# Sums by source: four one-hots on ScalarE in place of two on VectorE and two on GpSimd, and all loads on SyncE

### What is the reference?

```python
def _L0_gnn_ref(x, edge_index, edge_attr, ...):
    past, future = (edge_index[0], edge_index[1])      # src, dst
    x_p = x[past]
    x_f = x[future]
    flow_fwd = jnp.concatenate([x_f, x_p, edge_attr], axis=1)
    flow_bwd = jnp.concatenate([x_p, x_f, edge_attr], axis=1)
    flow_total_in = jnp.concatenate([flow_fwd, flow_bwd], axis=0)
    flow_processed = _mlp(flow_total_in, Wf1, bf1, Wf2, bf2)
    dest = jnp.concatenate([future, past], axis=0)
    flow_total = jax.ops.segment_sum(flow_processed, dest, num_segments=x.shape[0])
    return _mlp(flow_total, Wn1, bn1, Wn2, bn2)

def reference(x, src, dst, edge_attr_16, ...):
    h = jnp.maximum(_layernorm(x), 0.0)
    x = x + _L0_gnn_ref(h, edge_index, edge_attr_16, ...)
    h = jnp.maximum(_layernorm(x), 0.0)
    x = x + segment_sum(h[dst], src)
    return x
```

### Which lines change?

ScalarE makes all four one-hots of a group: four activations write |key - n| into a new buffer `away`, one for each tile, and one more makes relu(1 - away) of all four at once, which is 1 where the key equals n and 0 elsewhere. The keys come from `pairs` by a small copy for each window (`act_row`). GpSimd makes none, and VectorE only adds; TensorE waits for VectorE's adds out of a bank before it writes there again, where the one-hots gave that order before. The records have four windows of buffers instead of two, and SyncE issues all their loads.

```diff
-SC = 2
+SC = 4
...
-        src_row = sb("src_row", [P, SC, W])
+        act_row = sb("act_row", [P, 2, W])
+        away = sb("away", [P, U, P])
...
+        srec_in, hot_own = sems("srec_in", 2 * R), sem("act_hot_own")
+        ld_srec = [(ld_sd[r], ld_ea[r], srec_in[r], srec_in[R + r]) for r in range(R)]
...
 SyncE, load_records:
-                    for r in range(R // 2):
+                    for r in range(SP_LOADS):
...
 GpSimd:
-            def src_one_hots(i, first, last):
-                for w in range(SC):
-                    pool.wait_ge(src_rows_ready, i * SC + w + 1)
-                    nc.gpsimd.tensor_copy(src_row[:, w, :], pairs[:, bass.ds((i * SC + w) * W, W), 0]).then_inc(src_row_copied, 1)
...
-                        for u in POOL_HOT:
-                            ins = nc.gpsimd.tensor_scalar(s_oh[r][:, u, :], iota128[:, :], src_row[:, w, r * U + u:r * U + u + 1], None, ALU.is_equal)
-                        ins.then_inc(phot_ready, 1)
-            rounds_of(pool, NI // SC, src_one_hots)
...
 ScalarE:
-            def record_indices(i, first, last):
+            def record_indices(i, w):
+                for r in range(R):
+                    act.wait_ge(ld_srec[r][w], LD_BASE[w] + 16 * U * (i + 1))
+                    act.sem_inc(act_tick, 1)
+                    nc.scalar.copy(pairs[:, bass.ds((i * SC + w) * W + r * U, U), :],
+                                   srec[w][:, r * U:(r + 1) * U, HID + 1:REC].bitcast(I32)).then_inc(pair_ready, 1)
+
+            hots = Chain(act, hot_own, act_tick)
+
+            def src_one_hots(i, first, last):
+                hots.n, hots.base = 0, i * SC * (R + 1)
                 for w in range(SC):
+                    if w < SC - 1:
+                        record_indices(i, w + 1)
+                    elif not last:
+                        record_indices(i + 1, 0)
+                    act.wait_ge(src_rows_ready, i * SC + w + 1)
+                    act.sem_inc(act_tick, 1)
+                    hots.step(nc.scalar.activation(act_row[:, w % 2, :], pairs[:, bass.ds((i * SC + w) * W, W), 0], ACT.Copy))
                     for r in range(R):
-                        act.wait_ge(ld_srec[r][w], 16 * U * (i + 1))
-                        act.sem_inc(act_tick, 1)
-                        nc.scalar.copy(pairs[:, bass.ds((i * SC + w) * W + r * U, U), :],
-                                       srec[w][:, r * U:(r + 1) * U, HID + 1:REC].bitcast(I32)).then_inc(pair_ready, 1)
-                    if w > 0:
-                        if not last:
-                            load_records(i + 1, w - 1, False)
-                    elif not first:
-                        load_records(i, SC - 1, False)
+                        if not (first and w == 0):
+                            act.wait_ge(ssum_ready, (i * SC + w) * R + r + 1 - R)
+                            act.sem_inc(act_tick, 1)
+                        if not (first and w == 0 and r == 0):
+                            act.wait_ge(soh_ready, (i * SC + w) * R + r)
+                            act.sem_inc(act_tick, 1)
+                        for u in range(U):
+                            ins = nc.scalar.activation(away[:, u, :], iota128[:, :], ACT.Abs, bias=act_row[:, w % 2, r * U + u:r * U + u + 1], scale=-1.0)
+                        hots.step(ins)
+                        nc.scalar.activation(s_oh[r][:, :, :], away[:, :, :], ACT.Relu, bias=ones[:, 0:1], scale=-1.0).then_inc(soh_ready, 1)
+                        if r >= SP_LOADS:
...
 TensorE, sum_records:
-                        pe.wait_ge(phot_ready, v)
-                        pe.sem_inc(pe_tick, 1)
+                        if not (first and w == 0):
+                            pe.wait_ge(acc_done, NI * R + v - R)
+                            pe.sem_inc(pe_tick, 1)
...
 VectorE, records_summed:
-                        rows_ = src_rows(*window) if window and later == 0 else None
+                        if window and later == 0:
+                            rows_ = src_rows(*window)
+                            schain.wait(rows_)
+                            dve.sem_inc(src_rows_ready, 1)
                         for u in range(U):
                             if added is not None:
                                 schain.wait(added)
+                                if u == 0:
+                                    dve.sem_inc(acc_done, 1)
                             if u == 0:
                                 dve.wait_ge(ssum_ready, v)
                             added = schain.link(add_step(srcT, at[r * U:(r + 1) * U], s_bank[r][0:ACC, :], P, u))
-                            if window and u in DVE_HOT:
-                                if u == 0 and rows_ is not None:
-                                    schain.wait(rows_)
-                                    dve.sem_inc(src_rows_ready, 1)
-                                src_row_one_hot(*window, later, u)
...
-DVE_HOT, POOL_HOT = (0, 2), (1, 3)
+SP_LOADS = 4
+LD_BASE = (16 * U * NI, 16 * U * NI, 0, 0)
```

More of the change, by code:

```diff
@@ L280, in build @@
         consts = sem("consts")
-        pool_own, dve_own, act_own = sem("pool_own"), sem("dve_own"), sem("act_own")
+        pool_own, dve_own = sem("pool_own"), sem("dve_own")
         rearranged = sem("rearranged")
@@ L304, in build @@
         dve_d = sem("dve_d")
-        ld_srec = [sems(f"ld_srec{r}_", SC) for r in range(R)]
-        src_row_copied = sem("src_row_copied")
-        src_rows_ready, phot_ready = sem("src_rows_ready"), sem("phot_ready")
+        srec_in, hot_own = sems("srec_in", 2 * R), sem("act_hot_own")
+        ld_srec = [(ld_sd[r], ld_ea[r], srec_in[r], srec_in[R + r]) for r in range(R)]
+        src_rows_ready = sem("src_rows_ready")
         pair_ready, soh_ready, ssum_ready, dve_s = sem("pair_ready"), sem("soh_ready"), sem("ssum_ready"), sem("dve_s")
@@ L644, in _ @@
             nc.gpsimd.memset(srcT[:, NBP // 2:NBP, :], 0.0).then_inc(srcT_zeroed, 1)
-            def src_one_hots(i, first, last):
-                for w in range(SC):
-                    pool.wait_ge(src_rows_ready, i * SC + w + 1)
-                    pool.sem_inc(pool_tick, 1)
-                    nc.gpsimd.tensor_copy(src_row[:, w, :], pairs[:, bass.ds((i * SC + w) * W, W), 0]).then_inc(src_row_copied, 1)
[L651 to L656, removed]
-                        for u in POOL_HOT:
-                            ins = nc.gpsimd.tensor_scalar(s_oh[r][:, u, :], iota128[:, :], src_row[:, w, r * U + u:r * U + u + 1], None, ALU.is_equal)
-                        ins.then_inc(phot_ready, 1)
-            rounds_of(pool, NI // SC, src_one_hots)
             pool.wait_ge(h2_written, 16)
@@ L783, in _ @@
             act.wait_ge(sched_done, 2)
[L785 to L789, removed]
-                        act.sem_inc(act_tick, 1)
-                    for u in range(U):
-                        act.dma_start(srec[w][:, r * U + u, :], records[bass.ds(at[u], P), :]).then_inc(ld_srec[r][w], 16)
@@ L794, in record_indices, with load_records @@
-            def record_indices(i, first, last):
-                for w in range(SC):
-                    for r in range(R):
-                        act.wait_ge(ld_srec[r][w], 16 * U * (i + 1))
-                        act.sem_inc(act_tick, 1)
-                        nc.scalar.copy(pairs[:, bass.ds((i * SC + w) * W + r * U, U), :],
-                                       srec[w][:, r * U:(r + 1) * U, HID + 1:REC].bitcast(I32)).then_inc(pair_ready, 1)
-                    if w > 0:
-                        if not last:
-                            load_records(i + 1, w - 1, False)
-                    elif not first:
-                        load_records(i, SC - 1, False)
+            def load_records(i, w, r, first):
+                at = four(act, e0[0], (i * SC + w) * W + r * U, EP - W * P)
+                if not first:
+                    act.wait_ge(ssum_ready, (i * SC + w) * R + r + 1 - SC * R)
+                    act.sem_inc(act_tick, 1)
+                for u in range(U):
+                    act.dma_start(srec[w][:, r * U + u, :], records[bass.ds(at[u], P), :]).then_inc(ld_srec[r][w], 16)
@@ new lines, in record_indices @@
+            def record_indices(i, w):
[7 more added lines that the diff above has]
+                hots.n, hots.base = 0, i * SC * (R + 1)
+                for w in range(SC):
+                    if w < SC - 1:
[5 more added lines that the diff above has]
+                    hots.step(nc.scalar.activation(act_row[:, w % 2, :], pairs[:, bass.ds((i * SC + w) * W, W), 0], ACT.Copy))
+                    for r in range(R):
+                        if not (first and w == 0):
[3 more added lines that the diff above has]
+                            act.wait_ge(soh_ready, (i * SC + w) * R + r)
+                            act.sem_inc(act_tick, 1)
+                        for u in range(U):
```

(20 more changed lines are left out.)

### What does the profiler show before the change?

How to read it: one execution, slowest core, us unless ns; L and a number is a source line. 1 busy time by engine, 2 the same in 40 slices (tenths; PEclk the granted TensorE clock), 3 DMA queues, 4 the chain that set the end, 5 groups by cost and what they waited for, 6 DMA issues and landing times. The chain is left out here.

```text
span 9192.8 us, 126787 instructions
## 1 busy us (share of the span) xinstructions
PE 4450.1 (48%) x23195; PEld 3981.5 (43%) x23196; DVE 3306.5 (36%) x15347; ACT 1142.1 (12%) x3040; POOL 5225.0 (57%) x5768
## 2 busy tenths in 40 slices
PE   3555555555555555555555557666630333333335
PEld 3444444444444444444444446555520332333335
DVE  4333333333333333333333335666620322222224
ACT  2111111111111111111111112000000000000000
POOL 2555555555555555555555554555537566666663
PEclk7666656666666666666666667777755555555555
DMA  4121111111111111111111110333311111111111
GB/s 125 33 35 32 32 32 32 32 32 32 32 32 32 32 33 32 32 32 32 31 32 31 31 31 18 64 63 63 58 14 13 10 12 12 12 12 12 12 12 13
DMA packets 1134337, 290.41 MB, mean 32 GB/s; under 512 B 1017742, under 2 KB 1083661, under 8 KB 1133478
## 3 DMA queue, kind: packets, MB, share of 16 engines
q0 software_dynamic: 153824, 183.68, 8.4%
q1 hardware_dynamic: 860102, 63.26, 6.9%
q10 hardware_dynamic: 120192, 41.53, 2.1%
HBM read 223.49 MB, written 82.32 MB: 33 GB/s over the span
## 5 line engine op out<-in xcount | busy, mean ns | idle before, releaser
L623 POOL DMA_INDIRECT records<-rec,pos x1664 | 1649.0, 991 | 1929.0 <-DVE pos L1276 1408.7
L678 POOL DMA_INDIRECT ring<-h_rows,didx x1568 | 1496.3, 954 | 918.5 <-issue 472.1
L613 POOL DMA_INDIRECT ring<-t_rows,sidx x1568 | 1532.8, 978 | 483.5 <-issue 478.9
L953 PE MATMUL bank<-ring,ident 128*128 x3328 | 1092.6, 431 | 778.1 <-ACT cmb L748 686.7
L953 PEld LDWEIGHTS bank<-ring,ident 128*128 128x128 f32 x3328 | 879.7, 323 | 819.7 <-issue 809.9
L954 PE MATMUL bank<-w,cmb 113*128 113x128 f32 x3328 | 1020.0, 408 | 0.0
L1270 DVE TENSOR_TENSOR prod<-bank,q_row 128x392 f32<-128x392 f32 x416 | 235.6, 566 | 2083.8 <-remote 1918.6
L936 PE MATMUL bank<-oht,h 128*96 128x128 bf16 x1664 | 286.1, 304 | 1312.2 <-ACT oht L742 921.7
L1261 DVE TENSOR_TENSOR xs<-xs,bank 128x32 f32 x1664 | 304.1, 183 | 1675.3 <-remote 1128.2
L1261 DVE TENSOR_TENSOR acc<-acc,bank 128x65 f32 x1664 | 364.0, 219 | 1474.4 <-remote 1048.1
L954 PEld LDWEIGHTS bank<-w,cmb 113*128 113x128 f32 x3328 | 882.7, 324 | 0.0
(11 more groups left out here) (203 smaller groups left out, 6638.5 us busy)
## 6 DMA issues: line engine op xcount, KB each, us to landing
h<-records SPq DMA_DIRECT2D x832, 33.5 KB, 1.8
h<-records ACTq DMA_DIRECT2D x832, 33.5 KB, 1.8
rec_i<-by_d_sd SPq DMA_DIRECT2D x1664, 1.0 KB
cmb<-by_d_ea SPq DMA_DIRECT2D x1664, 8.0 KB
records<-rec,pos POOLq DMA_INDIRECT x1664
ring<-t_rows,sidx POOLq DMA_INDIRECT x1568
ring<-h_rows,didx POOLq DMA_INDIRECT x1568
by_d_ea<-in_ea ACTq DMA_DIRECT2D x8, 1579.0 KB, 25.6
```

The lines of the kernel that those rows point to most:

```text
L613: nc.gpsimd.indirect_dma_start(out=ring[:, m * W + r * U + u, :], out_offset=None, in_=t2_rows, in_offset=bass.IndirectOffsetOnAxis(ap=sid ...
L623: nc.gpsimd.indirect_dma_start(out=records, out_offset=bass.IndirectOffsetOnAxis(ap=pos[:, r, u:u + 1].bitcast(U32), axis=0), in_=rec[:, r ...
L678: nc.gpsimd.indirect_dma_start(out=h2g[:, w * W + t, :], out_offset=None, in_=h2_rows, in_offset=bass.IndirectOffsetOnAxis(ap=didx[:, k, t ...
L953: nc.tensor.matmul(p, ident[:, :], ring[:, bass.ds(at[u], 1), :].rearrange("p a c -> p (a c)"), start=True, stop=False)
```

### How long did it take before?

| what | value |
|---|---|
| time, median of 3 | 9194.99 us (9187.16 to 9195.45) |
| profiled execution, its own time | 9194.47 us |
| its span in the profile | 9192.8 us |
| busy TensorE / VectorE / ScalarE / GpSimd | 4450.1 / 3306.5 / 1142.1 / 5225.0 us |
| GpSimd's indirect scatter of records (L623) | 1649.0 us busy |
| first and last matmul of the sums by source (L1020) | 5756.0 and 6660.4 us |

### Did it help?

The kernel now needs 2.0% more time.

The changed kernel takes 9375.21 us (median of 8 runs, 9358.34 to 9391.49) where the kernel before takes 9191.28 us beside it: 184 us slower, ratio 1.0201 with a 95% interval of 1.0189 to 1.0212. The profiled execution's span grew from 9192.8 to 9372.8 us. 174 of these 180 us lie in the sums by source: from the first add of the stage to the end of the last, it took 906.4 us (5758.1 to 6664.4) and now takes 1080.1 (5757.0 to 6837.1). All that follows it took 7 us longer, which is within the spread of the runs (33 us) and is not explained here.

What follows compares the result with a forecast made beforehand. ScalarE, at about 2.55 us a group, was to pace the sums by source: 416 x 2.55 = 1060 us against 910, +150 us less a little for fewer loop turns, giving 9330 us, range 9170 to 9440.

Steps and rivals of the forecast that it cites:

- the engine named as the bottleneck: Sums by source: ScalarE would set the pace, 1060 us against 910 for the stage.
- the pace of ScalarE's one-hots: Sums by source, ScalarE: four Abs, one Relu, two own waits and copies, about 2.55 us a group.
- SyncE's 16 loads of a window: SyncE's queue, sums by source: sixteen unblocked issues took 8.85 us on ScalarE's queue, so SyncE stays below ScalarE.
- ScalarE's 10.2: Sums by source: ScalarE's forecast time in us for a window, which SyncE's load issuing was to stay below.
- each of the two waits for its own result: ScalarE, each group: two waits for its own results, 0.46 us together if they cost what VectorE's do.
- VectorE's links: VectorE before the change: each add waits for the one before; a bare link is idle for 0.23 us.
- VectorE's chain of adds: Sums by source: four dependent adds a group, 4 x 0.43 to 0.51, about 1.9 us, stay after the change.
- The way to a faster kernel that was named: ScalarE overlaps waits, 2.0 us a group; VectorE's 1.9 paces; stage about 830 us, 9115 in all; slower called most likely.

### Why the forecast of a slowdown held and its reason did not

The prediction was 9330 us, 9170 to 9440, slower; measured were 9375. The direction and the range held. The size was short by a quarter (139 us forecast above the kernel before, 184 measured), and the engine named as the bottleneck was the wrong one. That the time still came within 0.5% of the forecast is in part luck: the pace of ScalarE's one-hots, which was forecast, and the pace of SyncE's loads, which was not, lie near each other (2.45 and 2.6 us a group).

**The main cause: SyncE's instruction queue.** A load of one tile costs the queue 0.517 us of instructions (address arithmetic, a move and the DMA issue of 0.333 us) and each group another 0.515 us to read its four start addresses: 2.583 us a group of four tiles, where the whole stage went at 2.18 us a group while SyncE and ScalarE shared the loads. The stage has 416 groups: 416 x 2.583 = 1075 us, and the stage took 1080 instead of 906. Three runs show it. Moving all loads to SyncE in the kernel before, with every one-hot left on VectorE and GpSimd, took 9369.44 us, a ratio of 1.0202: the whole loss (the full change has 1.0201). Taking half of the Abs off ScalarE in the changed kernel left it at 9373.06 us. Shortening only SyncE's address reading, one read for a window in place of four, brought it to 9318.18 us.

**The step that failed: that SyncE's 16 loads of a window (four groups) take 8.85 us and so stay below ScalarE's 10.2.** The 8.85 us were read from the first sixteen loads on ScalarE's queue, ahead of its loop, from the first issue to the end of the last, so that they hold three readings of addresses where a window has four. In the changed kernel SyncE's own first four windows, ahead of its loop, took 9.6 to 9.9 us from start to start. In the loop SyncE takes 16 x 0.650 = 10.4 us a window. The trace of the kernel before had the right number: in the middle of the stage, one group's four loads and the next one's addresses took SyncE's queue from 6306.336 to 6308.899 us, 2.56 us, and four groups instead of two make that 4 x 2.56 = 10.3 us a window. SyncE's 344 us of waiting for TensorE in that stage were all the slack it had, and the second half of the loads needs 832 x 0.650 = 541 us. A term that comes as near to the leading one as this (13% below it) should be measured where it will run, not at the start.

**ScalarE's one-hots: the mechanism was right, the rank was not.** With SyncE relieved (three of four tiles loaded) the changed kernel took 9313.55 us, 129 us above the kernel before beside it, at ScalarE's own 2.45 us a group. The estimate was 2.55, though its terms as written add up to 2.58 to 2.65. Measured were: the four Abs 1.28 us (1.2 forecast), the Relu 0.72 (0.62 to 0.69), each of the two waits for its own result 0.12 (0.23 forecast, borrowed from VectorE's links), and the copies of indices and keys between two windows 0.85 us a window, 0.21 a group (0.3). The activations came out longer than forecast and the waits shorter. These 129 us and SyncE's 184 are not added: both work at the same time and the longer one is paid. The Trainium skill's page "ScalarE: Activation LUTs", section "What ACT_TABLE_LOAD costs", puts an activation whose bias is a pointer at 280 ns plus 0.833 ns for each column, with 93 ns of overlap between successive ones. By that an Abs (128 columns) is estimated at 387 ns, the Relu (512 columns) at 707 and four Abs in a row at 1.27 us. The trace agrees for the Abs, with a median of 386 ns and four in 1.28 us; the Relu measured 721 to 722.

**VectorE and GpSimd.** It was said that VectorE's chain of adds stays, at about 1.9 us a group, and no longer paces. It does not pace, but it is shorter than that: its four adds take 1.56 us from start to end once nothing stands between them, and VectorE then waits for TensorE: for 378 us of the stage, against 166 before. GpSimd's 527 us of work went away and gained nothing that the time shows, as SyncE's queue set the stage's pace.

**The way to a faster kernel that was named**, ScalarE at 2.0 us a group and VectorE setting the pace, did not come: ScalarE measured 2.45. Even with two of a group's four Abs left out and three of its four tiles loaded, the stage took 944 us. ScalarE then waits for VectorE to take the block's first node from the keys (119 us in 700); that this is what holds the stage there was not tested by a run.

On the loads, the Trainium skill's page "DMA: Bandwidth & Descriptors", section "Issuing engines are not separate DMA queues", says that issuing from several engines saves only the sequencer's time to issue, which is usually small beside the DMA. The first half agrees with these runs: the loads land 1.8 us after their issue with one queue as with two, and what two queues saved was issuing time. The second half does not hold for this stage: with 33.5 KB a load, 0.65 us of issuing for each load set the time of the stage, while the DMA engines were busy for 28% of it.

### What carries over to other kernels?

An engine that only issues DMAs has a pace too, and no busy column shows it: count the loads in its queue, take the time from one issue to the next in the loop where they will run, address reads included, and set it beside the pace of the compute. A queue that issues without a pause and never waits for a buffer is the first suspect, however idle the DMA engines are; a run that takes instructions off it alone decides, as here, where that took 61 us off the stage. And where two engines come out within a few per cent of each other, relieving the first gains only the few per cent up to the second: with a quarter of SyncE's loads left out, 129 of the 184 us stayed.

### What did the runs show of the hardware?

Reading sixteen start addresses into registers at once took 0.974 us on SyncE's queue, four at once 0.299: on these two sizes a read costs about 0.056 us for each further address. One long read in place of four short ones saved 0.22 us a window, and with the address arithmetic around it 0.04 us a load. A wait of ScalarE for its own last result cost 0.12 us from the end of one instruction to the start of the next, half of VectorE's 0.23 in the kernel before. TensorE's mean granted clock in the stage, between its two levels of 1.2 and 2.4 GHz, fell from 0.78 to 0.68 of the upper one; its matmuls were not what set the time: 694 us busy of 1083.
